# A four-layer graph network on one core: where helper tiles, clearings, loads and norms are made

**Profiler page.** The page is one execution under the profiler, slowest core; times in us unless marked ns, Lnnn a source line. Parts: engine busy times, 40 slices in busy tenths (PEclk is TensorE's granted clock), DMA queues, the critical chain, the costliest instruction groups (busy, mean ns, idle before and its releaser), DMA issues.

```text
span 1974.8 us, 32103 instructions
## 1 busy us (share of the span) xinstructions
PE 1326.3 (67%) x8487; PEld 869.1 (44%) x8487; DVE 1461.7 (74%) x3562; ACT 681.3 (35%) x1336; POOL 846.5 (43%) x909
## 2 busy tenths in 40 slices
PE   4899982035556555562586777638998996777677
PEld 3566661034445444451464444425555791111111
DVE  5899993168888888886667888774234617999998
ACT  3666610000000000000366777521000206676676
POOL 0000003357776777750055666500000215778865
PEclk9899996555555555555699888958998698899899
DMA  4899922032221111133022222210000200222211
GB/s 130 276 312 323 325 86 48 9 80 50 50 49 44 50 49 49 50 40 90 17 78 47 58 48 57 77 44 1 1 1 1 96 11 10 41 44 54 44 45 43
DMA packets 123336, 144.55 MB, mean 73 GB/s; under 512 B 21010, under 2 KB 106323, under 8 KB 122841
## 3 DMA queue, kind: packets, MB, share of 16 engines
q1 hardware_dynamic: 97408, 93.08, 15.3%
q0 software_dynamic: 25824, 50.18, 12.0%
HBM read 125.52 MB, written 17.66 MB: 73 GB/s over the span
## 4 chain that ended last, share of the span: by engine, by line
PE 33%; DVE 24%; issue 19%; DVEq 8%; DMA 7%; POOL 6%; ACT 1%; SPq 1%; ACTq 0%; POOLq 0%
PE ps L986 9%; PE ps L580 9%; PE ps L1041 4%; PE ps L1153 3%; DVE arena L1787 3%; DVEq L1454 3%; PE ps L1001 3%; DMA arena<-unit_rows,arena 3%; DVE arena L1833 3%; POOL arena L661 3%; DVE arena L1793 2%; DVE ps L1446 2%; PE ps L1083 2%; POOL sorted_lists L618 2%; POOL small L724 1%
## 5 line engine op out<-in xcount | busy, mean ns | idle before, releaser
L1041 PE MATMUL ps<-ident_bf,arena 128*128 128x128 bf16 x2272 | 267.8, 312 | 252.3 <-DVE small L1446 218.2
L1041 PEld LDWEIGHTS ps<-ident_bf,arena 128*128 128x128 bf16 x2272 | 230.7, 146 | 289.7 <-DVE small L1446 255.0
L640 POOL DMA_INDIRECT arena<-v_table,index_now x320 | 305.6, 955 | 105.7 <-issue 64.8
L1180 PE MATMUL ps<-arena 128*65 128x512 f32 x384 | 208.4, 670 | 48.3 <-DVE arena L1793 48.3
L986 PE MATMUL ps<-arena,adj 128*128 128x385 bf16 x1024 | 212.7, 331 | 9.8 <-DVEq L1237 9.8
L716 POOL DMA_INDIRECT arena<-head_rows,arena x144 | 179.9, 1249 | 63.6 <-issue 34.7
L661 POOL DMA_INDIRECT arena<-unit_rows,arena x144 | 138.6, 963 | 127.4 <-DVE arena L1600 49.9
L1278 DVE MAX8 arena<-ps 128x8 f32<-128x512 f32 x256 | 176.6, 690 | 10.3 <-PE ps L1001 7.5
L1446 DVE CUSTOM_DVE_ANT_0 ps<-arena,ps,small 128x2048 f32<-128x2048 f32 x71 | 167.2, 2355 | 17.5 <-issue 13.5
L1446 DVE CUSTOM_DVE_ANT_0 ps<-arena,ps 128x2048 f32<-128x2048 f32 x71 | 163.0, 2296 | 15.9 <-PE ps L1041 8.6
L580 PE MATMUL ps<-arena,adj 128*128 128x384 bf16 x1024 | 169.3, 327 | 6.7 <-DVEq L1699 6.7
(11 more groups left out here) (270 smaller groups left out, 2258.5 us busy)
## 6 DMA issues: line engine op xcount, KB each, us to landing
arena<-adj_t SPq DMA_DIRECT2D x128, 512.0 KB, 5.5
arena<-v_table,index_now POOLq DMA_INDIRECT x320, 2.5
x_rows<-arena SPq DMA_DIRECT2D x2, 2048.0 KB, 11.5
arena<-unit_rows,arena POOLq DMA_INDIRECT x144, 2.7
arena<-head_rows,arena POOLq DMA_INDIRECT x144, 2.8
head_rows<-arena SPq DMA_DIRECT2D x1, 2112.0 KB, 6.8
unit_rows<-arena SPq DMA_DIRECT2D x1, 2096.0 KB, 7.0
v_table<-arena POOLq DMA_DIRECT2D x32, 64.0 KB, 4.7
```

The lines of the kernel that those rows point to most:

```text
L640: pool.indirect_dma_start(gathered[:, s % SLOTS, :], None, table, bass.IndirectOffsetOnAxis(index_now[:, s:s + 1].bitcast(U32), 0)).then_i ...
L1041: ins = nc.tensor.matmul(ps[:, 4 * half + t // 4, (t % 4) * P:(t % 4 + 1) * P], column[:, tt:tt + 1].to_broadcast([P, P]), ident_bf[:], st ...
L1180: ins = nc.tensor.matmul(ps[0:FH + 1, 4 + b * 2 + h, :], cp[:, t, h, :], work3[w][:, h, :], start=(t == 0), stop=(t == T - 1))
```

**Starting point.**

| what | value |
|---|---|
| median of 3 runs | 1971.84 us |
| profiled execution, its own time | 1976.51 us |
| its span in the trace | 1974.8 us |
| VectorE (DVE) busy | 1461.7 us, 74% |
| TensorE (PE) busy | 1326.3 us, 67% |
| GpSimd (POOL) busy | 846.5 us, 43% |
| ScalarE (ACT) busy | 681.3 us, 35% |
| mean granted TensorE clock | 0.768 of full speed |

**Task.**

```python
h = relu(layernorm(x));  v = relu(adj @ (h @ W0) + b0)
x = x + max over neighbours m of v[m]                    # layer 0: pooling
h = relu(layernorm(x));  cos = beta * (h @ h.T) / (|h| |h|.T + 1e-7)
x = x + softmax(cos where adj else -1e9) @ h             # layer 1: cosine attention
h = relu(layernorm(x));  x = x + relu(normalised(adj + I) @ h @ W2.T + b2)   # layer 2
h = relu(layernorm(x));  x = x + two-head attention over adj, elu scores     # layer 3
```

**Modification.** The triangle `tri` and the zero row move from the arena to the tile `late` and are made at the start of GpSimd's program, and the wait for the zero row's store moves ahead of the gathers. The clearings of `pooled` and `dt_` move from the end of the list building to ahead of the wait for the sorted lists. The load of the pooled rows moves ahead of the wait for `pooled` in the DMA queue. The mark of nodes without neighbours (`none`) is added to x in one operation ahead of the wait for the pooled rows, and each of the 8 steps then adds four tiles in one operation. In the cosine layer the norms of the first two blocks are read from `inv_bc`, in whose place `inv_block` lies; only the third block is still loaded by DMA.

```diff
@@ -155,7 +155,6 @@
         keys = view(25728, 4096, F32).rearrange("p (i k) -> p i k", k=KEEP)
 
         tmp = [view(b, 4096, I32) for b in (0, 4096)]
-        tri = view(8192, 512, F32)
         flag = view(8704, 128, F32)
         cnt = view(8832, 128, F32)
         seen = view(8960, 128, F32)
@@ -235,6 +234,8 @@
         ident = sb("ident", [P, P], F32)
         ident_bf = sb("ident_bf", [P, P], BF16)
         late = sb("late", [P, NB], F32)
+        tri = late[:, 0:P]
+        no_features = late[0:1, P:2 * P]
         w2s = late[:, 0:F]
         b2s = late[:, F:2 * F]
         k3s = late[:, 2 * F:3 * F + 2]
@@ -389,10 +390,10 @@
             sp.dma_start(flat_dram, flat[:, 0:FAR * KEEP]).then_inc(sem("flat_out"), 16)
             sp.wait_ge(sem("flat_out"), 16)
             sp.dma_start(xr[LIST_END:P], x_rows[LIST_END:P]).then_inc(sem("xr_in"), 16)
+            sp.wait_ge(sem("pool_put"), 16 * T)
+            sp.dma_start(pooled, pool_dram.rearrange("(i q) f -> q i f", q=P)).then_inc(sem("pooled_in"), 16)
             sp.wait_ge(sem("pooled"), 1)
             sp.dma_start(xr[0:LIST_END], x_rows[0:LIST_END]).then_inc(sem("xr_in"), 16)
-            sp.wait_ge(sem("pool_put"), 16 * T)
-            sp.dma_start(pooled, pool_dram.rearrange("(i q) f -> q i f", q=P)).then_inc(sem("pooled_in"), 16)
 
             sp.wait_ge(sem("x0_sum"), J)
             sp.dma_start(x1_dram.rearrange("(i q) f -> q i f", q=P), xr).then_inc(sem("x1_out"), 16)
@@ -412,11 +413,10 @@
             sp.wait_ge(sem("unit"), J)
             sp.dma_start(flat1, flat_dram[:, 0:TURNS1 * 2]).then_inc(sem("flat_out"), 16)
             sp.wait_ge(sem("x1_out"), 16)
-            for j in range(BLOCKS):
-                if j >= 2:
-                    sp.wait_ge(sem("den1"), (j - 1) * T)
-                if j:
-                    sp.wait_ge(sem("inv_in"), j * 16)
+            for j in range(2, BLOCKS):
+                sp.wait_ge(sem("den1"), (j - 1) * T)
+                if j > 2:
+                    sp.wait_ge(sem("inv_in"), (j - 2) * 16)
                 inverse(j, j % 2)
             for j in range(BLOCKS):
                 sp.dma_start(x_part, rows_of(x1_dram, j)).then_inc(sem("x_part"), 16)
@@ -593,6 +593,11 @@
             nc.gpsimd.iota(key_col, [[0, 1]], base=P, channel_multiplier=1,
                            allow_small_or_imprecise_dtypes=True).then_inc(sem("made"), 1)
 
+            nc.gpsimd.memset(late[:, 0:2 * P], 0.0).then_inc(sem("tri0"), 1)
+            pool.wait_ge(sem("tri0"), 1)
+            nc.gpsimd.affine_select(out=tri, in_=tri, compare_op=ALU.is_gt, fill=-1.0, base=0,
+                                    pattern=[[1, P]], channel_multiplier=-1).then_inc(sem("made"), 1)
+            pool.dma_start(table[N:N + 1, :], no_features).then_inc(sem("zero_row"), 16)
             with pool.Fori(0, T // 2) as b:
                 for u in range(2):
                     pool.wait_ge(sem("v"), b * 2 + u + 1)
@@ -600,14 +605,6 @@
                                    ).then_inc(sem(f"v_stored{u}"), 16)
 
             pool.wait_ge(sem("agg0"), T)
-            nc.gpsimd.memset(tri, 0.0).then_inc(sem("tri0"), 1)
-            pool.wait_ge(sem("tri0"), 1)
-            pool.dma_start(table[N:N + 1, :], tri[0:1, :]).then_inc(sem("zero_row"), 16)
-
-            pool.wait_ge(sem("zero_row"), 16)
-
-            nc.gpsimd.affine_select(out=tri, in_=tri, compare_op=ALU.is_gt, fill=-1.0, base=0,
-                                    pattern=[[1, P]], channel_multiplier=-1).then_inc(sem("made"), 1)
             nc.gpsimd.iota(ids, [[P, T]], base=0, channel_multiplier=1).then_inc(sem("made"), 1)
             nc.gpsimd.iota(turn_of, [[1, N // SLOTS]], base=0, channel_multiplier=0,
                            allow_small_or_imprecise_dtypes=True).then_inc(sem("made"), 1)
@@ -623,6 +620,7 @@
 
             for u in range(2):
                 pool.wait_ge(sem(f"v_stored{u}"), 16 * (T // 2))
+            pool.wait_ge(sem("zero_row"), 16)
             pool.wait_ge(sem("listed"), LISTED["flat"])
             pool.wait_ge(sem("listed"), LISTED["control"])
             rounds = pool.value_load(control[0:1, 1, 0:1], min_val=1, max_val=T * KEEP // BODY)
@@ -851,7 +849,11 @@
 
             def norms_of(g):
                 if g % T == 0:
-                    act.wait_ge(sem("inv_in"), g // T * 16 + 16)
+                    if g // T < 2:
+                        act.wait_ge(sem("inv_bc"), 2 + J)
+                        act.wait_ge(sem("inv_out"), 16)
+                    else:
+                        act.wait_ge(sem("inv_in"), (g // T - 1) * 16)
                 spread_norms(g, g % T, g % 4, g // T % 2)
 
             norms_of(0)
@@ -878,7 +880,7 @@
             blocks = act.value_load(control[0:1, 1, 5:6], min_val=BLOCKS, max_val=J)
             with act.If(blocks > BLOCKS):
                 with act.Fori(BLOCKS, blocks) as j:
-                    act.wait_ge(sem("inv_in"), j * 16 + 16)
+                    act.wait_ge(sem("inv_in"), j * 16 - 16)
                     for t in range(T):
                         spread_norms(j * T + t, t, t % 4, 0)
                         exponents(j * T + t, t % 4)
@@ -1382,6 +1384,11 @@
             dve.wait_ge(sem("listed"), LISTED["lists"])
             c.up(nc.vector.memset(flat, N))
 
+            for u in range(2):
+                dve.wait_ge(sem(f"v_stored{u}"), 16 * (T // 2))
+            c.up(nc.vector.memset(pooled, 0.0))
+            dve.wait_ge(sem("vt"), 2 + J)
+            c.up(nc.vector.memset(dt_, 0.0))
             dve.wait_ge(sem("sorted_in"), 16)
             words = sorted_rows[:, :, KEEP // 2]
             c.up(nc.vector.tensor_scalar(turns, words, N.bit_length() - 1, None, ALU.logical_shift_right))
@@ -1424,9 +1431,6 @@
             c.wait(dve)
             nc.vector.memset(zero_col, 0.0).then_inc(sem("listed"), 1)
 
-            c.up(nc.vector.memset(pooled, 0.0))
-            dve.wait_ge(sem("vt"), 2 + J)
-            c.up(nc.vector.memset(dt_, 0.0))
             c.wait(dve)
             dve.sem_inc(sem("mask_used"), 2)
             dve.sem_inc(sem("row_max"), 2)
@@ -1484,6 +1488,8 @@
             c.up(nc.vector.tensor_scalar(turn_tile, turn_tile, float(FAR), None, ALU.min))
             nc.vector.memset(zero_col, 0.0).then_inc(sem("pooled"), 1)
             dve.wait_ge(sem("xr_in"), 32)
+            c.up(nc.vector.tensor_tensor(xr, xr, none.unsqueeze(2).to_broadcast([P, T, F]), ALU.add))
+            c.wait(dve)
             dve.wait_ge(sem("pooled_in"), 16)
             dve.sem_inc(sem("x0"), 2)
             with dve.Fori(0, J // 2) as g2:
@@ -1492,11 +1498,8 @@
                     four = pooled[:, bass.ds(g2 * 8 + u * 4, 4), :].rearrange("p k f -> p (k f)")
                     nc.vector.tensor_tensor(four, four, ps[:, u, :], ALU.max).then_inc(sem("x0"), 1)
                     dve.wait_ge(sem("x0"), g2 * 2 + u + 3)
-                    for k in range(4):
-                        i = g2 * 8 + u * 4 + k
-                        ins = nc.vector.scalar_tensor_tensor(tile(xr, i), tile(pooled, i), col(none, i),
-                                                             tile(xr, i), ALU.add, ALU.add)
-                    ins.then_inc(sem("x0_sum"), 1)
+                    to = xr[:, bass.ds(g2 * 8 + u * 4, 4), :].rearrange("p k f -> p (k f)")
+                    nc.vector.tensor_tensor(to, to, four, ALU.add).then_inc(sem("x0_sum"), 1)
             dve.wait_ge(sem("x0_sum"), J)
```

**Effect.** Run time went down by 1.2%.

The kernel after the change took 1949.14 us (median of 8 runs), against 1973.47 us before (8 runs). The ratio is 0.9883 (95% interval 0.9853 to 0.9914), so about 23 us were won, with 17 to 29 us inside the interval. The forecast was 1956 us, range 1946 to 1965. One of the 8 runs after took 2347.24 us at a mean granted clock of 0.544 and is left out of the ratio, and the others, like the runs of most kernels here, fall into two groups some 12 us apart that no trace explains (1948 and 1960 us after), so medians of a few runs are coarse and the parts are read from the traces. There the span fell from 1974.8 to 1944.9 us (the profiled execution after took 1946.48 us).

What follows compares the result with a forecast made beforehand. The prediction took the end to be set by a serial row of stages, each with its own limit; 4.5 + 4 + 4.5 + 3.5 = 16.5 us won gave 1955.5 us, predicted as 1956 us, range 1946 to 1965.

Steps and rivals of the forecast that it cites:

- Triangle and zero row: At the list building's start, on GpSimd beside VectorE's last sorting: moving them was counted as winning nothing.
- The clearings: Between list building and pooling: two of 3.5 us each hidden under the scatters; of 7 us, 3.5 counted as won.
- The join of pooling and x: Between pooling and the normalisation: 4.5 us from loading pooled rows earlier, plus 4 us from one add per step.
- the earlier load: Between pooling and the normalisation: pooled rows loaded ahead, leaving 3 us for x and one add; steps start 4.5 us earlier.
- the steps: Before the normalisation: marks and adds of 1.19 us become one add near 0.65 us; over eight steps 4 us taken.
- The norms: Start of the cosine layer: reading norms from their tile wins 4.5 us, if the first gathered rows don't end last.
- The way to end slower: In an aggregation, TensorE's clock drops from tenth 9 to 5 for one slice: about 25 us lost, 1980 us; slower 0.05.

**Why the prediction was right, and which term it missed.**

**The forecast and its miss.** The change was forecast to win 16.5 us (1956 us, range 1946 to 1965) and won about 24 us (1949.14 against 1973.47 us). The main cause of the measured outcome is that four serial stretches became shorter in the two traces: the sort at the start of the list building by 7.8 us, pooling by 6.0, the join of pooling and x by 7.8 and the start of the cosine layer by 5.0. The prediction had counted three of the four, at 16.5 us where they came to 18.8. That the measured time still lies inside the range comes from the range's width and not from the sum, which lacks the fourth.

**Triangle and zero row: counted as nothing, worth 7.8 us.** The step that failed was "The triangle and the zero row sit on GpSimd beside VectorE's last sorting; I count nothing." This takes the store of one 512-byte row for a short one that ends while VectorE still sorts. In the kernel before it took 15.6 us, from 294.68 to 310.3, and VectorE had run out of work at about 304; everything behind stood until the triangle was made. The store was late because the degrees, 4096 words of 4 bytes issued at 291.14, were in flight until 309.5. This is shown: with nothing changed in the kernel before but that the degrees are stored after the zero row, the same store took 1.6 us, the scan ran at 303.6 instead of 312.4, and the ratio was 0.9958 (0.9931 to 0.9984). With the triangle alone put back into the changed kernel the zero row took 13.5 us and the list building ended 6.5 us later. The Trainium skill, "DMA: Bandwidth & Descriptors", section "Queues, rings and completion order", says that the semaphore increment of a transfer is a strongly ordered write that lands only after every earlier write from that DMA engine, "across its queues". The trace agrees, with a landing at 310.3 right behind that of the words at 309.5, although the two stores came from different queues; whether the row's bytes or only its signal were late, no run here shows.

**The clearings: right in kind, a little small.** The prediction said that the two clearings, 3.5 us each, would hide under the scatters, and that of their 7 us only 3.5 would be won, since two small loads before the first dense row had been hidden by them. They take 3.47 us each, and the first dense half (VectorE's work on half the mask of one dense row, 2.3 us) came 7.5 us earlier behind the list's end, and not 3.5. The forecast had left out what stood beside the small loads: with late clearings the first gather of pooling is issued behind the clearings, while 1792 KB of x are being loaded. With the clearings alone put back the gathered rows took 6.8 us to land, and VectorE went on 4.8 us after the first mask was ready. With the change VectorE did wait 2.81 us for the first mask, as the forecast expected of the loads in front of it, and then 1.47 us for a gather that ran beside the load of x. That the load slows the gathers is read from the times (rows used 7.1 to 7.7 us after the issue of the first gather beside it, 3.0 us ahead of it); no run moved it. Over pooling as a whole four traces with early clearings are 4.7 us shorter than three with late ones (6.0 in the pair of before and after, 4.2 with the clearings alone put back). With the clearings alone put back the ratio to the kernel before was 0.9919 (0.9887 to 0.9951), against 0.9883 for the whole change; the two intervals overlap.

GpSimd's scatters kept their pace beside a clearing that ran from 317.55 to 321.02 in the kernel after:

```profile
317.24 0.98 POOL L615 DMA_INDIRECT sorted_lists<-arena  x1 [0.30 <-issue]
...
318.53 0.97 POOL L615 DMA_INDIRECT sorted_lists<-arena  x1 [0.31 <-issue]
```

The issues stand 1.29 us apart here; in the trace of the kernel before, where no clearing runs beside them, they stand 1.26 to 1.29 us apart from the second on. The Trainium skill, "SBUF — State Buffer", section "Who interferes with whom", says that a VectorE instruction with at most one SBUF input, outside the two-port modes, does not contend with GpSimd. This trace agrees, with 1.29 us between scatters beside the clearing, which reads nothing from SBUF; in which mode it ran no run here shows.

**The join of pooling and x: the sum right, the split not.** Forecast were 4.5 us from the earlier load and 4 us from the steps; measured are 2.9 and 5.0. The first step began 10.8 us behind the end of pooling instead of 13.7. The term that was too small is the load of 16 partitions of x: it took 4.4 us, where 3 were put down; the addition of 128x4096 took 4.42 us, where 4.5 were. The steps won more because, besides the add that is 0.50 us shorter in each (1.19 to 0.69 us, 4.0 us together), VectorE's idle time fell too, at the turns of the loop from some 0.3 us to 0.05 to 0.11: eight steps take 12.0 us instead of 17.0. With this part put back alone the join took 31.3 us against 22.8.

**The norms: right.** Forecast 4.5 us, measured 5.0. The prediction left open whether the gathered rows of the far tiles would then end last. VectorE does now wait 1.81 us for them at the 23rd step, which it did not before, but the layer ends earlier by all that it starts earlier: with the loads put back the layer took 289.1 us from its clearing to its last store, with the change 282.0.

**The way to end slower** did not come in the profiled execution: the mean granted clock was 0.774 after and 0.768 before, and a matmul of the two aggregations took 330 and 328 ns in the mean, against 331 and 327 ns before. The forecast's price for it was a little high: a slice of 49 us at 5 tenths instead of 9 comes to 49 x 4/9, some 22 us, where it put 25.

**The rest.** Beside the 26.6 us of the four stages the two spans differ by 3.3 us: 0.6 ahead of the sort, 0.3 in the list building, 1.2 from the layer norm's statistics to the cosine layer and 1.2 behind the cosine layer's first product. That last stage takes 978.4 to 982.3 us in the seven traces, so its 1.2 us lie within their scatter. The stretch ahead of the cosine layer took 57.6 to 58.0 us in the three traces in which the norms of the first blocks are loaded, and 56.8 to 57.3 in the four in which they are not; why, none of these runs shows.

**What to carry to other kernels.**

A small transfer that is waited for is costed by its time from issue to landing in the trace, and not by its size: 512 bytes took 15.6 us beside 4096 single words and 1.6 us without them. So look for what else is in flight when it is issued, and move either of the two; constants that need no input are best made where nothing waits. When work is moved out of one wait, look at what ends last next: of 7.6 us that two clearings held back the first dense half, 4.7 were won over the stage, since VectorE then waited for a mask and for a gather beside the load of x. That load isn't needed until pooling ends, some 485 us later, and no run here has tried to issue it behind the first gathers.

**What the runs showed of the hardware.**

The store of 4096 words of 4 bytes took 15.5 to 18.4 us in the traces, some 4 ns a word, and held back the completion of a 512-byte store from another queue (13.5 and 15.6 us, against 1.6 us when the words came later) and of a 64 KB store (16.4 against 1.8 us). The load of 256 KB of x into 16 partitions took 4.4 and 4.8 us, while the loads of 256 KB of x into 128 partitions took 2.7 to 3.2 us in the same two traces (a broadcast of norms to 128 partitions, 256 KB too, took 3.7 and 3.8 us). A gather issued while 1792 KB of x were being loaded took 6.8 and 7.4 us to land in two traces, against 2.5 us for the median gather.
